# Both seams of a block solve rearranged: who clears, who builds, who evicts, and where two gate rows run

**Profile.** How to read it: one execution, slowest core, us unless ns; L and a number is a source line. 1 busy time by engine, 2 the same in 40 slices (tenths; PEclk the granted TensorE clock), 3 DMA queues, 4 the chain that set the end, 5 groups by cost and what they waited for, 6 DMA issues and landing times.

```text
span 2530.4 us, 53460 instructions
## 1 busy us (share of the span) xinstructions
PE 2215.0 (88%) x15692; PEld 1589.5 (63%) x15709; DVE 1935.1 (76%) x2851; ACT 1448.4 (57%) x3052; POOL 1112.4 (44%) x1220
## 2 busy tenths in 40 slices
PE   5978999978977999978798999879779999668885
PEld 2654777754645777746546777646447777467774
DVE  4887787846985878848885878659867878589996
ACT  3857555536954555538674555459555555236665
POOL 0550455531621555514603555406304555366661
PEclk9999999979997999989997999989989999789997
DMA  1115111211132112211051112111231121300000
GB/s 33 46 36 187 45 58 61 63 43 42 40 125 93 50 59 66 62 39 42 23 197 38 58 60 64 50 42 42 96 129 42 58 62 60 119 21 25 30 13 15
DMA packets 170285, 154.04 MB, mean 61 GB/s; under 512 B 13648, under 2 KB 145296, under 8 KB 170192
## 3 DMA queue, kind: packets, MB, share of 16 engines
q1 hardware_dynamic: 167888, 150.78, 19.2%
q10 hardware_dynamic: 2304, 2.10, 0.2%
HBM read 115.08 MB, written 37.75 MB: 60 GB/s over the span
## 4 chain that ended last, share of the span: by engine, by line
PE 63%; POOL 10%; DVE 10%; issue 8%; ACT 4%; POOLq 2%; DMA 1%; SPq 0%; DVEq 0%; ACTq 0%
PE ps L1191 9%; PE ps L1203 8%; PE ps L1096 8%; PE ps L1260 8%; POOL diag L449 6%; PE ps L1247 6%; PE ps L1217 5%; PE ps L1239 5%; PE ps L1088 4%; PE ps L1253 3%; POOL rs L458 3%; PE ps L1212 2%; DVE ps L1828 2%; PE ps L1945 2%; POOLq L449 1%
## 5 line engine op out<-in xcount | busy, mean ns | idle before, releaser
L449 POOL TENSOR_TENSOR diag<-gam,kkm x224 | 173.6, 775 | 331.6 <-ACT arena L612 246.3
L931 DVE SCALAR_TENSOR_TENSOR arena<-ps,convwb,arena 128x508 f32<-128x508 f32 (+2 forms) x384 | 283.9, 739 | 37.0 <-DVE arena L931 17.1
L502 POOL TENSOR_TENSOR gl<-arena,gh 128x512 fp32r<-128x512 f32 x128 | 163.8, 1280 | 275.8 <-ACT gh L697 275.8
L1096 PE MATMUL ps<-xh,wh 128*128 128x512 f32 x512 | 224.4, 438 | 54.1 <-DVE wl L844 25.5
L697 ACT CAST gh<-arena 128x512 fp32r<-128x512 f32 x128 | 79.2, 619 | 334.4 <-DVE arena L967 334.4
L822 DVE SCALAR_TENSOR_TENSOR arena<-ps,convwb,arena 128x508 f32<-128x508 f32 (+2 forms) x384 | 255.2, 733 | 0.0
L436 POOL TENSOR_TENSOR wl<-w_raw,wh 128x256 fp32r<-128x256 f32 x128 | 95.1, 743 | 318.9 <-ACT wh L575 318.9
L1203 PE MATMUL ps<-arena 32*32 32x224 f32 (+3 forms) x4096 | 225.1, 320 | 0.0
L955 DVE TENSOR_TENSOR arena<-arena,ps 32x512 f32<-32x512 f32 x128 | 88.8, 694 | 165.7 <-PE ps L1217 165.6
L1096 PE MATMUL ps<-xl,wh 128*128 128x512 f32 x512 | 206.3, 403 | 0.0
L1096 PE MATMUL ps<-xh,wl 128*128 128x512 f32 x512 | 204.4, 399 | 0.0
(11 more groups left out here) (240 smaller groups left out, 5651.1 us busy)
## 6 DMA issues: line engine op xcount, KB each, us to landing
w_raw<-in_L_attn_W_qkv SPq DMA_DIRECT2D x256, 128.0 KB, 2.3
zs_scratch<-diag SPq DMA_DIRECT2D x64, 512.0 KB, 2.9
arena<-zs_scratch SPq DMA_DIRECT2D x128, 256.0 KB, 2.8
wo<-in_L_attn_W_out SPq DMA_DIRECT2D x128, 128.0 KB, 2.1
diag<-in_L_attn_W_z SPq DMA_DIRECT2D x64, 128.0 KB, 2.5
w_raw<-in_L_attn_W_z SPq DMA_DIRECT2D x32, 128.0 KB, 2.4
zw<-in_L_attn_W_z SPq DMA_DIRECT2D x32, 128.0 KB, 2.2
gam<-in_x SPq DMA_DIRECT2D x4, 512.0 KB, 4.2
```

The source lines that it names most:

```text
L449: pool.tensor_tensor(diag[q, bass.ds(kh * 2 * GB, 2 * GB), :].rearrange("p (h b) t -> p h b t", h=2), gam[q, bass.ds(2 * kh, 2), :, q], kk ...
L502: pool.tensor_tensor(gl, g32, gh.bitcast(F32), ALU.subtract).then_inc(c_low, 1)
L931: nc.vector.scalar_tensor_tensor(acc, bank(2, GB, P)[:, :, 0:P - tap], convwb[:, tap, bass.ds(2 * kh + h + 2 * KH, 1)], acc, ALU.mult, ALU ...
L1096: ins = nc.tensor.matmul(dst, wp[:, part, k, :], xp[:, k, :], start=(k == 0 and term == 0), stop=(k == DK - 1 and term == 2))
```

**Timings so far.**

| What | Value |
|---|---|
| measured, three runs | 2516.81, 2522.45, 2523.38 us; median 2522.45 |
| the profiled execution | 2532.09 us, span 2530.4 us, granted clock 0.938 |
| PE busy | 2215.0 us, 88% of the span |
| DVE, ACT, POOL busy | 1935.1, 1448.4, 1112.4 us |
| chain that ended last, by engine | PE 63%, POOL 10%, DVE 10%, issue 8%, ACT 4% |
| the second group's gate rows on PE, in the chain | from 721.18 us, 55.21 us (32 rows of two products, 1.72 us a row) |
| the load of the next value weights behind the gate rows, in the chain | from 778.49 us, 4.38 us |

**Computes.**

```python
x = x + _L0_attn_ref(_layernorm(x), ...)      # the part that the change touches
# in it: 16 key heads, 32 value heads of 128, causal convolution of 4 taps, silu
def step(state, inp):
    q_t, k_t, v_t, g_t, b_t = inp
    state = state * jnp.exp(g_t)[..., None, None]
    kv_pred = jnp.einsum('bhk,bhkv->bhv', k_t, state)
    delta = b_t[..., None] * (v_t - kv_pred)
    state = state + jnp.einsum('bhk,bhv->bhkv', k_t, delta)
    out_t = jnp.einsum('bhk,bhkv->bhv', q_t, state)
    return (state, out_t)
rms = core * jax.lax.rsqrt(jnp.mean(core * core, axis=-1, keepdims=True) + EPS)
gated = rms * norm_gamma * jax.nn.sigmoid(z)      # z = x @ W_z
out = gated.reshape(B, S, value_dim) @ W_out
x = x + _L0_xattn_ref(_layernorm(x), ctx_2048, ...)
x = x + _L0_ffn_ref(_layernorm(x), ...)
```

**Change tried.**

`diagI` is a second view of `diag`, with the column of the block outermost; the inverses are stored in it, so that an eviction writes in order and the copy of a unit's inverse to `tst` reads with a stride. ACT clears `inv`, with a copy scaled by zero, where POOL had a memset. DVE builds the blocks of three heads and POOL those of thirteen; two of DVE's three come before the last head's mask. The seeding products of the residual move ahead of the last head's products. The system transposes go through four banks, and gate rows 0 and 1 run between them on PE, in banks 2 and 3, where all gate rows now go. At the second seam the inverses go through five banks; ACT evicts five of the eight bankfuls and DVE three, and `n_part`, the first value head's first tap and its other taps now stand ahead of them. DVE's and POOL's waits there are for the substitution, and no longer for all evictions.

```diff
@@ -154,6 +154,7 @@
+        diagI = diag[:, :, :].rearrange("p a b -> p (a b)").rearrange("p (c q) -> p c q", c=SB)
...
@@ -277,9 +278,13 @@
-        SOLVE_BANKS = (4, 5, 7)
+        SOLVE_BANKS = (4, 5, 7, 6)
+        INV_BANKS = (3, 4, 5, 6, 7)
+        ROW_BANKS = (2, 3)
         EVAC = SB // 4
-        LATE = 2
+        BY_ACT = 5
+        LATE = 3
+        PER_LATE = NSB * LATE + EVAC - BY_ACT
...
@@ -464,10 +469,6 @@
                 for kh in range(KH - LATE, KH):
                     norms(g * KH + kh, kh)
-                pool.wait_ge(seeded, 2 * g + 2)
-                apart(pool)
-                pool.memset(inv[:, :, :, :], 0.0).then_inc(b_zero, 1)
-
...
@@ -490,7 +491,8 @@
-                pool.wait_ge(b_inv, EVAC * (g + 1))
+                pool.wait_ge(b_v, 2 * (SB - 1) * (g + 1))
+                apart(pool)
                 n0 = g * NU
                 m_next(0, 0)
...
@@ -633,15 +635,21 @@
                     copies(KH - 2 + i, k0 + KH - 2 + i)
 
+                act.wait_ge(seeded, 2 * g + 2)
+                act.wait_ge(a_nmm, 2 * (k0 + KH) + 2)
+                apart(act)
+                nc.scalar.activation(inv.rearrange("p a i c -> p (a i c)"), ones[:, 0:1].to_broadcast([P, NSB * SB * SB]),
+                                     ACT.Copy, scale=0.0).then_inc(b_zero, 1)
                 round_vz(ld_wv, v_proj, v_hi, g * NU, 0, 0, 0)
                 act.wait_ge(expA, 2)
+                act.wait_ge(b_str, EVAC * (g + 1))
                 apart(act)
...
-                    nc.scalar.activation(zs[p][:, e, :], bank(4 + e), ACT.Tanh, scale=0.5).then_inc(z_act, 1)
+                    nc.scalar.activation(zs[p][:, e, :], bank(ROW_BANKS[e]), ACT.Tanh, scale=0.5).then_inc(z_act, 1)
...
@@ -655,12 +663,6 @@
-                for r in range(EVAC):
-                    act.wait_ge(b_itr, g * EVAC + r + 1)
-                    nc.scalar.copy(diag[:, :, 4 * r:4 * r + 4].rearrange("p q c -> p c q"),
-                                   bank(SOLVE_BANKS[r % 3], 4, P)).then_inc(b_inv, 1)
-
-
...
@@ -696,7 +698,16 @@
+                def inverse_out(r):
+                    act.wait_ge(b_itr, g * EVAC + r + 1)
+                    nc.scalar.copy(diagI[:, 4 * r:4 * r + 4, :], bank(INV_BANKS[r % 5], 4, P)).then_inc(b_inv, 1)
+
+                act.wait_ge(b_v, 2 * (SB - 1) * (g + 1))
                 vtap0(0, n0)
+                for r in range(BY_ACT):
+                    inverse_out(r)
+                act.wait_ge(b_itr, EVAC * (g + 1))
+                apart(act)
                 vsilu(n0)
                 vtap0(1, n0 + 1)
...
@@ -872,17 +883,21 @@
                 norms(KH - 2, k0 + KH - 2)
-                masked(KH - 1, k0 + KH - 1)
-                norms(KH - 1, k0 + KH - 1)
-                dve.wait_ge(a_ev, 2 * (k0 + KH))
-                apart(dve)
-                for kh in range(KH - LATE, KH):
+
+                def late_blocks(kh):
                     for blk in range(NSB):
                         q = slice(blk * SB, (blk + 1) * SB)
                         nc.vector.tensor_tensor(
                             diag[q, kh * 2 * GB:(kh + 1) * 2 * GB, :].rearrange("p (h b) t -> p h b t", h=2),
                             gam[q, 2 * kh:2 * kh + 2, :, q],
                             kkm[q, kh:kh + 1, :, q].to_broadcast([SB, 2, GB, SB]), ALU.mult).then_inc(b_late, 1)
+
+                apart(dve)
+                for kh in range(KH - LATE, KH - 1):
+                    late_blocks(kh)
+                masked(KH - 1, k0 + KH - 1)
+                norms(KH - 1, k0 + KH - 1)
+                late_blocks(KH - 1)
...
@@ -904,7 +919,7 @@
                     nc.vector.tensor_tensor(
-                        sysT[:, 4 * r:4 * r + 4, :, :], bank(SOLVE_BANKS[r % 3], 4, NSB, SB),
+                        sysT[:, 4 * r:4 * r + 4, :, :], bank(SOLVE_BANKS[r % 4], 4, NSB, SB),
                         betT[:, :, 4 * r:4 * r + 4].rearrange("p a i -> p i a").unsqueeze(3)
                         .to_broadcast([P, 4, NSB, SB]), ALU.mult).then_inc(b_sys, 1)
...
@@ -915,12 +930,15 @@
-                def n_next(kh, h):
+                def n_part(kh, h):
                     nc.vector.tensor_tensor(nm[:, :, 0, :],
                                             gam[:, bass.ds(2 * kh + h, 1)].rearrange("p a b t -> p (a b) t"),
                                             kkm[:, bass.ds(kh, 1)].rearrange("p a b t -> p (a b) t"),
                                             ALU.mult).then_inc(c_t, 1)
-                    nc.vector.tensor_copy(tst, diag[:, bass.ds((2 * kh + h) * GB, GB), :]).then_inc(c_t, 1)
+
+                def inverse_part(kh, h):
+                    nc.vector.tensor_copy(tst, diagI[:, :, bass.ds((2 * kh + h) * GB, GB)]
+                                          .rearrange("p c q -> p q c")).then_inc(c_t, 1)
...
@@ -966,10 +984,21 @@
-                dve.wait_ge(b_inv, EVAC * (g + 1))
-                n_next(0, 0)
+                dve.wait_ge(b_v, 2 * (SB - 1) * (g + 1))
+                apart(dve)
+                n_part(0, 0)
                 for tap in range(1, TAPS):
                     vtap(0, 0, n0, tap)
+                for i in range(2):
+                    dve.wait_ge(st_zs[i], 16 * (NU // 4) * (g + 1) + 16)
+                apart(dve)
+                for r in range(BY_ACT, EVAC):
+                    dve.wait_ge(b_itr, g * EVAC + r + 1)
+                    nc.vector.tensor_copy(diagI[:, 4 * r:4 * r + 4, :], bank(INV_BANKS[r % 5], 4, P)).then_inc(b_late, 1)
+                dve.wait_ge(b_inv, BY_ACT * (g + 1))
+                dve.wait_ge(b_late, PER_LATE * (g + 1))
+                apart(dve)
+                inverse_part(0, 0)
                 vtap(0, 1, n0 + 1, 1)
...
                 def unit(n, kh, h, kh1, h1, j=0, prev=True, prev2=True, later=True, later2=True):
-                        n_next(kh1, h1)
+                        n_part(kh1, h1)
+                        inverse_part(kh1, h1)
                     w_half(n, h)
                     if later2:
                         vtap(kh + 1, h, n + 2, 1)
...
@@ -1145,12 +1175,10 @@
-                for i in range(2):
-                    norm_rows(k0 + KH - 3 + i)
-                    products(k0 + KH - 2 + i)
-                    sums(k0 + KH - 2 + i)
-                norm_rows(k0 + KH - 1)
-                pe.wait_ge(a_tap, 6 * KH * (g + 1) + 12)
+                norm_rows(k0 + KH - 3)
+                products(k0 + KH - 2)
+                sums(k0 + KH - 2)
+                pe.wait_ge(a_tap, 6 * (k0 + KH - 1) + 12)
                 pe.wait_ge(ld_xg, 16 * (g + 1))
                 apart(pe)
                 for b in range(GB):
@@ -1158,21 +1186,47 @@
                         ins = nc.tensor.matmul(bank(k, GB, P)[:, b, :], xg[:, b, k * P:(k + 1) * P], ident[:, :],
                                                start=(b == 0), stop=False, skip_group_check=True)
                 ins.then_inc(seeded, 1)
-
+                norm_rows(k0 + KH - 2)
+                products(k0 + KH - 1)
+                sums(k0 + KH - 1)
+                norm_rows(k0 + KH - 1)
...
+                def gate_row(n, p, e, j):
+                    pe.wait_ge(ld_zw[2 * p + e], 16 * (g * (NU // 4) + j + 1))
+                    pe.wait_ge(z_act, 2 * n + 1)
+                    for k in range(DK):
+                        ins = nc.tensor.matmul(bank(ROW_BANKS[e]), zw[2 * p + e][:, k, :], xf[k], start=(k == 0),
+                                               stop=(k == DK - 1))
+                    ins.then_inc(z_mm, 1)
...
                 pe.wait_ge(b_diag, NSB * (KH - LATE) * (g + 1))
-                pe.wait_ge(b_late, NSB * LATE * (g + 1))
+                pe.wait_ge(b_late, PER_LATE * g + NSB * LATE)
                 apart(pe)
-                for r in range(EVAC):
-                    if r >= 3:
-                        pe.wait_ge(b_sys, g * EVAC + r - 2)
+
+                def system_rows(r):
+                    if r == 3:
+                        pe.wait_ge(b_betT, g + 1)
+                    if r >= 4:
+                        pe.wait_ge(b_sys, g * EVAC + r - 3)
                     for c in range(4):
-                        ins = nc.tensor.transpose(bank(SOLVE_BANKS[r % 3], 4, P)[:, c, :], diag[:, :, 4 * r + c], ident[:, :])
+                        ins = nc.tensor.transpose(bank(SOLVE_BANKS[r % 4], 4, P)[:, c, :], diag[:, :, 4 * r + c], ident[:, :])
                     ins.then_inc(b_str, 1)
+
+                for r in range(4):
+                    system_rows(r)
+                pe.wait_ge(a_tap, 6 * KH * (g + 1) + 12)
+                pe.wait_ge(xf_ready, DK * (g + 1))
+                apart(pe)
+                gate_row(g * NU, 0, 0, 0)
+                for r in range(4, 6):
+                    system_rows(r)
+                gate_row(g * NU + 1, 0, 1, 0)
+                for r in range(6, EVAC):
+                    system_rows(r)
...
                         outputs(n - 1, 1 - i)
-                pe.wait_ge(xf_ready, DK * (g + 1))
```

(17 more changed lines are left out.)

**Forecast.** The prediction took a relay between engines, four times over from phase A to the unit loop, as the bound. Its seam gains summed to 15 us a group, 60 in four: 2522 - 60 = 2462 us, range 2442 to 2490.

**Effect.** The edit saved 2.4% of the run time.

The changed kernel takes 2460.69 us (median of four runs, 2454.12 to 2465.08) against 2519.87 us before in the same measurement: ratio 0.9762, 95% interval 0.9738 to 0.9785. The profiled execution took 2465.08 us (span 2463.3), against 2532.09 (span 2530.4) before.

What follows compares the result with a forecast made beforehand.

Steps and rivals of the forecast that it cites:

- 15 us a group: Phase A to unit loop: the forecast's total gain per group, 60 us in four groups.
- The second seam would take about 7 us from ACT's cast: Second seam, ACT's cast to first `systems`: about 7 us instead of 15.3, with evictions split and taps and projection beside them.
- the split between two engines: Second seam: inverse evictions shared by two engines, about 5 us for the bankfuls, against 7.09 us of serial evictions.
- The betas would be ready about 5.5 us earlier: First seam: DVE through the scalings about 5.5 us earlier, with one head less on POOL and shorter scalings.
- The scalings were to shrink by about 3 us: First seam: scalings behind POOL's blocks shrink by about 3 us; `floor` alone took 3.57 us beside POOL's memset.
- The two gate rows among the system transposes would cost the substitution about 1 us: First seam: gate rows among the system transposes cost DVE about 1 us before the substitution.
- the 4.4 forecast: First seam: substitution begins near 716.3 instead of 720.74, 4.4 us earlier.
- The path of the gate rows, their stores and the load behind them, not the substitution, would open the second seam, about 2 us behind it: Second seam's opening: ACT goes on near 776 after gate rows, store and load; the substitution ends near 774.
- The cast itself would come 7 us earlier: Before the second seam: ACT goes on to its cast near 776 instead of 782.96.
- the 6.4 us forecast: Gate rows: the last ends near 770 instead of 776.4, thirty remaining after the transposes at 1.72 us.
- That wait: Gate rows: rows 2 and 3 wait for weights that load into `diag` only after the transposes, near 718.
- The strided copy to `tst` might cost 0.6 us a unit: Unit loop: copy costs DVE 0.6 us more in 128 units, 77 us, giving 2540 us; held unlikely, slower 0.03.

**Why the prediction was right, and where a step and a term were off.**

The forecast was 2462 us from 15 us a group; 2460.69 us was measured, and the four seams gave 56.5 us, 14.1 us a group. The main cause is the second seam: what doesn't need the inverses now runs beside their eviction. From ACT's cast of the next value weights to the first `systems` (the first matmuls of the unit loop) it fell from 15.2 to 6.8 us, the mean of four groups. With only the old order put back there (evictions first, then the first value head's taps and the projection) that stretch took 13.1 us and the kernel 2488.95 us, 28 us more than the changed one, 24 of them in the seams. The total was forecast well; one step of the path and one term of the sum were not.

- **The second seam would take about 7 us from ACT's cast.** It took 6.8, and 7.1 in the group that was forecast. But the forecast gave part of it to the split between two engines. With ACT evicting all eight bankfuls the stretch took 6.7 us and the kernel 2460.04 us: the split is worth nothing, since PE's 32 transposes take 5.4 us and one engine at 0.6 us a bankful keeps up. What was not named is the layout: an eviction took 1.06 us before and takes 0.59 now. Undone alone it costs 1.1 us a group, since the taps run beside it. Nor was it named that the projection itself would take 1.6 us, not the 2.9 of before: PE's clock is at its higher level there, as the last section shows.
- **The betas would be ready about 5.5 us earlier.** They were, by 5.0 us (from a group's first projection 110.3 us before and 105.3 after). The scalings were to shrink by about 3 us, and DVE's took 3.4 us instead of 6.3. Putting the clearing of `inv` back on POOL gave 107.7 us, so 2.4 us are the clearing's. The rest, 2.6 us, is that of DVE's third head and the new places together, not taken apart.
- **The two gate rows among the system transposes would cost the substitution about 1 us.** This term was mis-sized: from the transposition of the betas to the first step of substitution it went from 7.4 to 10.3 us, 2.9 us more. DVE runs dry twice (1.47 and 1.32 us in the second group) behind a gate row of 1.72 us, in spite of four banks. With the rows behind all transposes the stretch is 7.2 us, and the kernel takes 2450.24 us, 10 us less than the changed one. The substitution starts only 2.1 us earlier, not the 4.4 forecast.
- **The path of the gate rows, their stores and the load behind them, not the substitution, would open the second seam, about 2 us behind it.** This step failed. Before the change that path did open it: ACT's cast came 4.3 to 4.8 us behind the end of the substitution. In the changed kernel the cast still comes last in the order of time, but only 0.5 us behind the end of the substitution in three groups of four (2.1 in the other), and ACT soon catches up with PE. What everything waits for is PE's transposes, which begin 0.14 to 0.28 us behind the substitution's end in every group, and the chain that ended last goes through the substitution. Where the gate rows were put behind the transposes, the cast came 0.8 to 1.2 us behind the substitution, later than in those three groups, and the first `systems` came 7.4 to 7.7 us behind its end all the same. So a microsecond at the start of the substitution is one at the end of the seam, which is why the two early rows cost what they did.
- **The cast itself would come 7 us earlier.** It comes 5.7 us earlier, counted from the group's first projection (179.9 us before, 174.1 after). The last gate row gained less than the 6.4 us forecast: on PE it ends 4.1 us earlier, and 0.9 us further behind the betas than before, since rows 0 and 1 are followed by the wait for the weights of row 2, 2.35 us in the second group. That wait had been forecast. What had not is that the load behind the rows would take 2.7 to 2.9 us from issue to landing, against 4.2 to 4.5 before; why is open.
- **The strided copy to `tst` might cost 0.6 us a unit.** It costs 0.07 us (0.220 to 0.294), and the loops between groups took 344 to 349 us after against 346 to 350 before: DVE had room for it.

That the total came within 2 us is in part luck. The first seam gave 2.3 us a group less than forecast (2.1 instead of 4.4), and what lies from the start of the substitution to `systems` gave about 1.2 us a group more than forecast (12 instead of 10.8). That leaves the seams 3.5 us short of 60, and the loops, forecast as unchanged, gave about 3 us between the medians (59.2 - 56.5).

**What to carry to other kernels.**

At a seam where one engine empties buffers and others wait, first ask what of the next stage doesn't need the buffers and start that beside it: here it was worth 6 us a group, and a second evicting engine nothing, since the engine that filled the banks set the pace. When two paths meet at a seam, the one that opens it can change with the edit: before, the gate rows did, and afterwards the substitution. So ask which of them is last after the change before you move work from the one into the other. Work moved early into a chain is paid by the chain; leave it where it fills a wait that is there anyway, as the two gate rows do behind the transposes (the kernel takes 10 us less with them there). Undo each part of a combined change by itself: this one held a part that lost.

**What the runs showed of the hardware.**

**The clock at the loop's start.** The windows view gives busy time and count of each engine, then the granted clock, for the 40 us behind the first `systems` of the second group: the kernel before, the changed one, and the changed one with the old order of the second seam put back. The numbers behind the length are PE, PEld, DVE, ACT and POOL, then the clock as a share of full speed, the DMA share and GB/s.

```profile
798.30:838.30 40.00, 36.68 (x286) 27.69 (x286) 24.17 (x39) 14.98 (x40) 13.41 (x16) 0.73 0.11 31
```

```profile
774.30:814.30 40.00, 36.67 (x374) 27.99 (x374) 32.00 (x50) 20.53 (x56) 18.89 (x22) 1.00 0.20 58
```

```profile
778.30:818.30 40.00, 36.67 (x286) 27.62 (x286) 24.44 (x39) 14.87 (x40) 13.32 (x16) 0.73 0.10 31
```

PE is recorded as equally busy in all three, but at 0.73 it gets through 286 matmuls and at 1.00 through 374. In the 110 us that follow each kernel does 1073 or so, 9.75 a microsecond, so a loop that starts like that is about 9 us behind at that point (88 / 9.75). Not all of that is left at its end. In the kernel before, the loop that started at 0.73 took 350 us and the one at 1.00 took 346, the latter with a lower clock towards its end (0.90 against 0.94). The four groups had 1.00, 0.73, 0.81 and 0.73 before, and 0.96, 1.00, 1.00 and 0.83 after; with the old order put back two of four had 0.73.

The projection in front of the loop shows the two levels, 1.2 and 2.4 GHz: its products start every 0.43 us with the old order (775.13, 775.56; granted clock 0.50) and every 0.24 us in the changed kernel (772.70, 772.94; granted clock 1.00). In the kernel before they are 0.43 us apart in all four groups, where PE had idled 5.6 to 6.0 us just before; in the changed kernel 0.23 in all four, where it came straight from the transposes. With the old order PE had idled 4.3 to 4.4 us, and they are 0.43 apart in three groups, and in the fourth 0.23 at first and 0.43 from the fourth product on. So the six products take 2.9 us or 1.6. That part of the gain had not been forecast. The Trainium skill, TensorE: Matmul & The Clock Gate, section "What's actually happening", tells of a gate between 1.2 and 2.4 GHz that follows how busy PE has been; the trace agrees on the two levels, with products 1.8 times as far apart, and mostly it was idling that came before the lower one (with the old layout one group had it without). How the loop's own start goes is less plain: with the old order and the same idle time two groups had 0.94 and two 0.73, and in one of the latter the clock stood at 0.50 from 788 to 803 us while PE was recorded as busy for 10 us of the last 10. Why some groups of the same program start at the higher level and others at the lower is open. The loops between groups took 340 to 354 us in all these traces, and which part of that is the clock's was not isolated.

**Which of DVE's operations a POOL operation holds back.** With the clearing back on POOL, DVE's two products `rk` and `sqn` ran in 0.23 and 0.22 us beside the memset, and `floor`, with one input, took 3.19 us, to the memset's end. Beside POOL's sums, which read two tiles (1.42 and 1.26 us, in the changed kernel), the same two products took 1.18 and 1.30 us. The Trainium skill, SBUF — State Buffer, section "Who interferes with whom", has this rule: a DVE operation with two SBUF inputs contends with a POOL operation that reads SBUF but not with one that only writes, and a copy or a `tensor_scalar` can take both port pairs and then shuts POOL out or is shut out for the whole instruction. These rows agree with it. POOL's two sums hold back two of DVE's products in either kernel: `betp` before (2.44 us for two), `rk` and `sqn` after. What went with the memset is the block of 3.2 to 3.6 us on `floor`, and the stretch to the betas became 2.4 us shorter.

**Writing with a stride.** Copies of 128x512 from PSUM took 1.06 us on ACT with a destination stride of 32 elements (128 bytes) and 0.59 in order; on DVE 1.05 and 0.68. The Trainium skill, SBUF — State Buffer, section "Door 1: The DMA port swizzle", speaks of 16-byte lines in SBUF and a penalty for each access that crosses to a new one; these writes agree with it, as each element of the strided ones lies in another line. That the lines are the reason was not isolated.
